# One graph kernel, its stage between layers rebuilt: the destination's factor in the one-hot matrix

**Trace summary.** How to read it: one execution, slowest core, us unless ns; L and a number is a source line. 1 busy time by engine, 2 the same in 40 slices (tenths; PEclk the granted TensorE clock), 3 DMA queues, 4 the chain that set the end, 5 groups by cost and what they waited for, 6 DMA issues and landing times. The chain is left out here.

```text
span 4341.2 us, 106325 instructions
## 1 busy us (share of the span) xinstructions
PE 3300.4 (76%) x21755; PEld 2649.1 (61%) x21755; DVE 3067.6 (71%) x10262; ACT 1840.1 (42%) x4408; POOL 2910.8 (67%) x3005
## 2 busy tenths in 40 slices
PE   5899994888887777767777767777677777677775
PEld 4898883555556666546666556566566666565663
DVE  3666667777776777776777777777767777777777
ACT  3344443555544443434344344344434334443433
POOL 1777764777753777746777737777367777377774
PEclk8899997999988999989999989999899999899997
DMA  5677663666652555535555535555355554355552
GB/s 153 209 208 208 205 176 102 190 194 196 193 162 74 155 156 154 155 100 153 155 156 155 152 99 156 155 156 154 95 156 155 156 155 143 106 156 155 156 154 88
DMA packets 387496, 668.04 MB, mean 154 GB/s; under 512 B 73118, under 2 KB 213228, under 8 KB 387321
## 3 DMA queue, kind: packets, MB, share of 16 engines
q0 software_dynamic: 140960, 385.28, 30.4%
q1 hardware_dynamic: 230681, 254.24, 19.3%
q10 hardware_dynamic: 15808, 28.06, 1.7%
HBM read 609.56 MB, written 57.74 MB: 154 GB/s over the span
## 5 line engine op out<-in xcount | busy, mean ns | idle before, releaser
L210 POOL DMA_INDIRECT xg<-gcn_table,idx x2080 | 2001.0, 962 | 931.0 <-issue 492.4
L1074 PE MATMUL ps<-S,ring_b 128*128 128x128 f32 x8320 | 1350.0, 285 | 638.3 <-ACT ring_b L1105 633.1
L1074 PEld LDWEIGHTS ps<-S,ring_b 128*128 128x128 f32 x8320 | 1137.3, 191 | 1052.7 <-ACT ring_b L1105 511.2
L1105 ACT ACTIVATE ring_b<-ring_a,dinv_src 128x256 f32<-128x256 f32 x2080 | 1057.4, 508 | 1617.8 <-DVE ring_a L1151 1617.6
L1151 DVE TENSOR_TENSOR ring_a<-ps,xg 128x256 f32<-128x256 f32 x2080 | 874.5, 420 | 614.0 <-DMA xg<-gcn_table,idx 569.5
L1064 PE MATMUL ps<-conv,attr_in 128*128 x4160 | 1254.6, 384 | 15.1 <-DMA attr_in<-attr_T 15.1
L1167 DVE TENSOR_TENSOR acc<-acc,ps 128x256 f32 x2080 | 862.8, 415 | 157.4 <-PE ps L1074 157.0
L1064 PEld LDWEIGHTS ps<-conv,attr_in 128*128 128x128 f32 x4160 | 640.6, 194 | 18.6 <-issue 16.2
L1147 DVE TENSOR_SCALAR S<-iota_f,dst_rel 128x128 f32<-128x128 f32 x2080 | 631.5, 304 | 0.3 <-issue 0.2
L210 POOL DMA_INDIRECT xg<-xl_table,idx x416 | 435.9, 1048 | 171.6 <-issue 112.5
L210 POOL DMA_INDIRECT xg<-x_l_rows,idx x416 | 400.9, 964 | 168.6 <-issue 113.7
(11 more groups left out here) (183 smaller groups left out, 3100.5 us busy)
## 6 DMA issues: line engine op xcount, KB each, us to landing
attr_in<-attr_T SPq DMA_DIRECT2D x520, 256.0 KB
acc<-xr_table SPq DMA_DIRECT2D x416, 128.0 KB
xg<-gcn_table,idx POOLq DMA_INDIRECT x2080
attr_T<-attr_out ACTq DMA_DIRECT2D x104, 256.0 KB
attr_in<-in_edge_attr SPq DMA_DIRECT2D x78, 256.0 KB
gcn_table<-stage SPq DMA_DIRECT2D x130, 128.0 KB, 1.7
xg<-x_l_rows,idx POOLq DMA_INDIRECT x416
xg<-xl_table,idx POOLq DMA_INDIRECT x416
```

The costliest lines, as they stand in the source:

```text
L210: pool.indirect_dma_start(xg[:, c, 0:width], None, table, bass.IndirectOffsetOnAxis(ap=idx[:, c:c + 1], axis=0)).then_inc(arrived[g], 16)
L1074: last = nc.tensor.matmul(o[:, a * P:a * P + P], ring_b[:, c % RING, a * P:a * P + P], S[:, c % RING, :], start=True, stop=True)
L1105: nc.scalar.activation(ring_b[:, c % RING, :], ring_a[:, c % RING, :], ACT.Relu, scale=dinv_src[:, ds(k * NC + c, 1)]).then_inc(c_msg, 1)
```

**Timings so far.**

| what | us |
|---|---|
| median of 3 runs (lowest, highest) | 4347.27 (4345.19, 4352.08) |
| span of the profiled execution | 4341.2 |
| last gather of layer 1 issued to first of layer 2, GpSimd idle | 64.35 |
| last sum of layer 5 added to `acc` | at 4285.1 |
| end of that execution | at 4341.2 |
| busy TensorE, VectorE, ScalarE, GpSimd | 3300.4, 3067.6, 1840.1, 2910.8 |

**Reference program.**

```python
deg = zeros(n).at[row].add(1.0) + 1.0
dinv = deg ** (-0.5)
norm = (dinv[row] * dinv[col])[:, None]
for l in range(5):
    xl = h @ W[l] + b[l]
    ee = edge_attr @ We[l] + be[l]
    msg = norm * relu(xl[row] + ee)
    agg = zeros_like(xl).at[col].add(msg)
    conv = agg + relu(xl + root[l]) / deg[:, None]
    hbn = (conv - conv.mean(0)) * rsqrt(conv.var(0) + 1e-5) * gamma[l] + beta[l]
    if l < 4:
        hbn = relu(hbn)
    h = hbn + h
out = layernorm(x1 + h)
```

**Patch.**

- The one-hot matrix is made by one `scalar_tensor_tensor`, which also multiplies it by a slice of `dinv_b`, so `acc` needs no multiplication behind the loop; the statistics read the sums as they are.
- The root term moves from the table stage into the edge loop: table rows come back from HBM, one tile of 128 nodes per 16 edge tiles, through VectorE, ScalarE and TensorE (against the identity).
- The table's matmuls read `hT` itself in eight PSUM banks, without the copy; scale, shift and update go in blocks of 512 nodes, shared by VectorE and ScalarE.
- Edge tiles are taken in the order of the edges. The gathers are unrolled, one semaphore for each of 16 slots, and `acc` is zeroed by GpSimd. The layers are unrolled, too.
- The last stage adds x1 on GpSimd ahead of the last layer's gathers and transposes both summands into one PSUM tile.

```diff
+                def in_order(to, columns):
+                    return nc.vector.tensor_copy(to.rearrange("p (c k) -> p c k", c=NC),
+                                                 columns.rearrange("p (k c) -> p c k", c=NC))
+
+                in_order(src_s, src_idx[:, 0:NT])
+                in_order(dst_s, dst_rel[:])
+                in_order(dinv_s, dinv_src[:])
+                nc.vector.memset(base_s[:, NT:NT + 2], 0)
+                in_order(base_s[:, 0:NT], base_i[:])
+                dve.wait_ge(lw_in, 80)
                 nc.vector.tensor_tensor(b_rows, b_rows, be_rows, ALU.add)
-
-
-        BN_LINKS = 5 * HALVES
-        GROUP = RING * P
-        node_tiles = fifths[:].rearrange("p s (a n) -> p s a n", a=HALVES)
+                nc.vector.tensor_tensor(be_rows, root_b, be_rows, ALU.subtract)
...
-                with pool.Fori(0, L) as l:
-                    gathers(pool, gcn_table, D, cidx_ready, cxg_in, l)
+                for l in range(L):
+                    if l > 0:
+                        for a in range(HALVES):
+                            pool.wait_ge(bn_update[a], l * NBLOCK)
+                    nc.gpsimd.memset(acc[:], 0.0).then_inc(acc_zero, 1)
+                    if l == L - 1:
+                        for j in range(NBLOCK):
+                            for a in range(HALVES):
+                                to = x1T[:, a, block_cols(j)]
+                                nc.gpsimd.tensor_tensor(to, to, hT[:, a, block_cols(j)], ALU.add).then_inc(x1_added, 1)
+                    for q in range(RING):
+                        pool.wait_ge(t_out[q], 16 * (l + 1) * stores(q))
+                    for t in range(NT):
+                        c = t % NC
+                        if t >= NC:
+                            pool.wait_ge(c_sum, of(l * NT + t - NC))
+                        pool.indirect_dma_start(xg[:, c, 0:D], None, gcn_table,
+                                                bass.IndirectOffsetOnAxis(ap=src_s[:, t:t + 1], axis=0)
+                                                ).then_inc(cxg_in[c], 16)
...
+                for l in range(L):
+                    def part(i, a):
+                        last = nc.tensor.matmul(ps[i % BANKS][:, 0:D], hT[:, a, tile_cols(i)], W_all[:, HALVES * l + a, :],
+                                                start=(a == 0), stop=(a == HALVES - 1))
+                        if a == HALVES - 1:
+                            last.then_inc(t_mm, 1)
+
+                    def updated(i, a):
+                        if l > 0 and i % 4 == 0:
+                            pe.wait_ge(bn_update[a], (l - 1) * NBLOCK + i // 4 + 1)
+
+                    for a in range(HALVES):
+                        for i in range(BANKS):
+                            updated(i, a)
+                            part(i, a)
+                    for i in range(BANKS, NROW):
+                        pe.wait_ge(t_row, l * NROW + i - BANKS + 1)
                         for a in range(HALVES):
...
+                            updated(i, a)
+                            part(i, a)
...
                     def edge_term(k, c):
                         n = (l * KT + k) * NC + c
-
-                        pe.wait_ge(cat_in[c // G], 16 * ((l) * KT + k + 1))
-                        nc.tensor.matmul(ps[c % RING][:, 0:D], attr_in[:, c // G, c % G, :],
-                                         We_all[:, ds(l, 1), :].rearrange("p i n -> p (i n)"),
+                        pe.wait_ge(cat_in[c // G], 16 * (l * KT + k + 1))
+                        pe.wait_ge(c_sum, reuse(n))
...
                         n = (l * KT + k) * NC + c
                         pe.wait_ge(c_msg, of(n))
                         pe.wait_ge(c_acc, reuse(n))
-                        o = ps[RING + c % RING]
+                        o = ps[RING + c % 2]
                         for a in range(HALVES):
                             last = nc.tensor.matmul(o[:, a * P:a * P + P], ring_b[:, c % RING, a * P:a * P + P],
                                                     S[:, c % RING, :], start=True, stop=True)
                         last.then_inc(c_mm, 1)
...
-                    pipelined(pe, [(3, edge_term), (0, sums)])
+                    def root_sums(k, c):
+                        if c == 10 and not (isinstance(k, int) and k >= NROW):
+                            pe.wait_ge(r_msg, l * NROW + k + 1)
+                            for a in range(HALVES):
+                                last = nc.tensor.matmul(ps[6][:, a * P:a * P + P], root_msg[:, a * P:a * P + P], ident[:],
+                                                        start=True, stop=True)
+                            last.then_inc(r_mm, 1)
+
...
+                for i in range(NROW):
+                    if i >= BANKS:
+                        pe.wait_ge(f_row, i - BANKS + 1)
+                    for a in range(HALVES):
+                        if i % 4 == 0:
+                            pe.wait_ge(bn_norm[a], (L - 1) * NBLOCK + i // 4 + 1)
+                            pe.wait_ge(x1_added, HALVES * (i // 4) + a + 1)
+                        o = ps[i % BANKS][:, a * P:a * P + P]
+                        nc.tensor.matmul(o, acc[:, a, tile_cols(i)], ident[:], start=True, stop=False)
+                        last = nc.tensor.matmul(o, x1T[:, a, tile_cols(i)], ident[:], start=False, stop=True)
+                    last.then_inc(f_T, 1)
...
+                for l in range(L):
                     def message(k, c):
                         wait_apart(act, c_sum, of((l * KT + k) * NC + c))
-
                         nc.scalar.activation(ring_b[:, c % RING, :], ring_a[:, c % RING, :], ACT.Relu,
-                                             scale=dinv_src[:, ds(k * NC + c, 1)]).then_inc(c_msg, 1)
-
-                    pipelined(act, [(0, message)])
+                                             scale=dinv_s[:, ds(k * NC + c, 1)]).then_inc(c_msg, 1)
+
+                    def ahead(k, c):
+                        pass
+
+                    def root_message(k, c):
+                        if c == 8 and not (isinstance(k, int) and k >= NROW):
+                            wait_apart(act, r_sum, l * NROW + k + 1)
+                            nc.scalar.activation(root_msg, root_sum, ACT.Relu,
+                                                 scale=invdeg_n[:, ds(k, 1)]).then_inc(r_msg, 1)
+
...
+                        act.wait_ge(bn_mean, HALVES * l + a + 1)
+                        nc.scalar.activation(bn(a, SD), bn(a, VAR), ACT.Sqrt, bias=eps[:]).then_inc(bn_sd, 1)
+
+                    def norm(a, j):
+                        to = acc[:, a, block_cols(j)]
+                        nc.scalar.activation(to, to, ACT.Identity, scale=bn(a, SCALE), bias=bn(a, SHIFT)
+                                             ).then_inc(bn_norm[a], 1)
+
+                    act.wait_ge(bn_shift, HALVES * (l + 1))
+                    for j in range(EARLY):
+                        norm(1, j)
+                    for j in range(EARLY, NBLOCK):
+                        if l == 0 and j == EARLY:
+                            act.wait_ge(bn_norm[0], l * NBLOCK + EARLY)
+                        norm(0, j)
...
+                for l in range(L):
+                    def rows(i):
+                        q = i % RING
+                        dve.wait_ge(t_mm, l * NROW + i + 1)
+                        if l * stores(q) + i // RING > 0:
+                            dve.wait_ge(t_out[q], 16 * (l * stores(q) + i // RING))
+                        nc.vector.tensor_tensor(rows_out[:, q, :], ps[i % BANKS][:, 0:D], b_all[:, l, :],
+                                                ALU.add).then_inc(t_row, 1)
+
+                    def update(a, j):
+                        to = hT[:, a, block_cols(j)]
+                        dve.wait_ge(bn_norm[a], (l - 1) * NBLOCK + j + 1)
+                        nc.vector.scalar_tensor_tensor(to, acc[:, a, block_cols(j)], 0.0, to,
+                                                       ALU.max, ALU.add).then_inc(bn_update[a], 1)
+
+                    if l > 0:
+                        for a in range(HALVES):
+                            for j in range(EARLY):
+                                update(a, j)
+                    for j in range(NBLOCK):
+                        tiles_j = range(4 * j, min(NROW, 4 * j + 4))
+                        for i in tiles_j:
+                            if l > 0 and j + EARLY < NBLOCK and i % 2 == 0:
+                                update(i // 2 % 2, j + EARLY)
+                            rows(i)
 
                     def add_rows(k, c):
...
+                        n = (l * KT + k) * NC + c
                         dve.wait_ge(c_mm, reuse(n))
-                        nc.vector.tensor_scalar(S[:, c % RING, :], iota_f[:], dst_rel[:, ds(k * NC + c, 1)], None,
-                                                ALU.is_equal)
+                        nc.vector.scalar_tensor_tensor(S[:, c % RING, :], iota_f[:], dst_s[:, ds(k * NC + c, 1)],
```

(157 more changed lines are left out.)

189 lines of the change are left out of this document (74 added, 115 removed).

**Forecast.** The prediction took the gathers, 1.266 us each, to bound an unchanged loop. Savings outside it of 63 + 4 + 3 + 19 = 89 us, of which 85 were kept, gave 4262 us, range 4225 to 4325.

**Outcome.** Run time went up by 5.7%.

The kernel after takes 4596.12 us (median of four runs, 4590.6 to 4598.3), the kernel before 4347.9 us beside it. The ratio is 1.0573, with a 95% interval from 1.0558 to 1.0588: 248 us slower, where 85 us faster was forecast.

What follows compares the result with a forecast made beforehand.

Steps and rivals of the forecast that it cites:

- The loop stays as it is: Edge loop inside a layer: gathers bound it, and the added dinv in S and two root operations per 16 tiles fit VectorE's slack.
- The rival: Edge loop: 16 more register loads, two-source S or a waiting gather cost 0.08 us a tile, 166 us, 4428 us; slower 0.12.
- The stages: Between layers, GpSimd's 64.35 us without issuing shrinks to 43 us, last gather to first, giving back 21 us in three transitions.
- the 5 us ahead of the last sum: First term of the 43 us between layers: from last gather until last sum, one slot to wait for instead of four.
- Ahead of layer 5: Transition where GpSimd also adds x1 in 14 blocks, some 19 us: about 60 us in all, 4 us given back.
- The end: Behind the last sum: 40 us instead of 56.1, and 3 us less before it, 19 us given back.
- the beginning: Ahead of layer 1: perhaps 3 us given back.
- 3 x 21 + 4 + 3 + 19 = 89: Total gain in us: three transitions between layers, then ahead of layer 5, ahead of layer 1, and the end; 85 kept.

**Why the prediction was wrong.**

**The main cause.** The changed kernel is slower because a register load of 16 window starts, added once in 16 edge tiles (a chunk), begins two columns behind a multiple of 16 and takes 3.65 us instead of 1.10 us; VectorE stands still for it, TensorE runs dry for 4.4 us, and its granted clock then falls from 1.00 to 0.50 of 2.4 GHz for 6 us. With nothing changed but the start of that load (from a shifted copy of the row) the kernel took 4229.01 us instead of 4596.12 us, which is 2.75% faster than the kernel before (ratio 0.9725, 0.9708 to 0.9741). With the load left as it was and TensorE kept busy through the stall, by eight matmuls whose result nobody reads, it took 4375.88 us. So about 220 us of the 367 us come from the fallen clock and about 147 us from the stall itself. A clock a little below 1.00 cost nothing that can be seen where no stall was left: with the load started at a multiple of 16 the clock was 0.95 (2100 to 2400 us) at 4229.01 us, and with the second load left out it was 1.00 at 4230.59 us.

**"The loop stays as it is": the step that failed.** The prediction held that what is added to the edge loop fits into VectorE's slack, and put its cost at nothing without a price for the added load. Before, a chunk of 16 tiles took 16 x 1.266 = 20.3 us, set by the gathers. VectorE could do a tile in 0.86 us (between two sums in the trace before, the first two lines below), 13.8 us a chunk, and its one load took 1.1 us, so it had some 5 us of slack a chunk. After, a tile takes it 0.925 us (between two sums in the trace after, the last two lines), and a chunk needs 16 x 0.925 = 14.8 us, 3.84 + 1.07 us of gaps for loads and about 1.3 us for the root term: 21 us, over the 20 us of 16 gathers at 1.25 us.

```profile
1909.79 0.41 DVE L1167 TENSOR_TENSOR acc<-acc,ps 128x256 f32 x1
1910.65 0.41 DVE L1167 TENSOR_TENSOR acc<-acc,ps 128x256 f32 x1
```

```profile
2302.18 0.41 DVE L1261 TENSOR_TENSOR acc<-acc,ps 128x256 f32 x1
2303.11 0.41 DVE L1261 TENSOR_TENSOR acc<-acc,ps 128x256 f32 x1
```

Waits for TensorE at half its clock make 23.1 us of it (601.4 us of the second loop over 26 chunks). That is 68.2 us a layer and 341 us in all. The term missing from the sum was the load's price; only the count of loads was seen. The trace before had a row with 1.10 us for a load, and at that price, measured with the load started at a multiple of 16, the loop is as forecast (529.8 us for the first, 534.4 us before). No row of the trace before shows the 3.65 us of a load that starts elsewhere.

**The rival was named and priced too low.** The prediction's way to a slower kernel was a loop slowed by 16 more register loads and the two-source `S`, at 0.08 us a tile, 166 us, with a chance of 0.12. It was the right place, and 0.164 us a tile (341.1 us over 2080 tiles). But 0.08 us a tile is 1.3 us a chunk, and the load alone took 3.65 us. Of the rival's parts the load decided: with the one-source compare put back and both loads kept the kernel still took 4552.78 us, only 43 us less, and without the second load, `S` still from two sources, 4230.59 us. The falling clock, the larger part of the loss, was not in it.

**The stages were right.** From last sum to first gather the forecast was 38 us (43 less the 5 us ahead of the last sum); measured were 38.6, 37.8 and 37.8 us, where 56.2 to 56.6 us had been. With the load started at a multiple of 16 GpSimd's pause between gathers into layer 2 is 35.72 + 5.64 + 2.14 = 43.5 us against the forecast 43. Ahead of layer 5 x1 is added in 14.18 us where 19 had been estimated, and the stage took 50.6 us instead of 57.8. The end fell from 56.1 to 44.2 us, where 40 was forecast; the beginning gave 19.5 us instead of 3, since the table of layer 1 starts at 1341.37 instead of 1353.31 us and its 100 matmuls take 21.82 us. Some 10 us of these 19.5 may be scatter of single executions: in the variants of the changed kernel, nearly the same up to there, the first gather of layer 1 stood anywhere from 1365.8 to 1376.2 us. In all 93.4 us came from outside the loops, where 3 x 21 + 4 + 3 + 19 = 89 had been forecast, some 3 us a layer of it for the end of the loops. So the forecast of 4262 us was near the time of the kernel with its load started at a multiple of 16, 4229 us. Of the 33 us between them about half lies in the beginning, where scatter has a part, and most of the rest in the loops, which gave back more than the 3 us a layer (the first took 529.8 us against 534.4 us before).

**How much slack a stall needs.** With the long load put into the kernel before, and nothing else, it took 4487.88 us, 142 us more, although by the sum of its work and its loads VectorE would have needed only 18.8 us of the 20.3 us of a chunk. Such a sum misses what a stall does to the next engine: there, too, the clock of TensorE was 0.51 for 5.4 us behind one stall, and 0.85 over 400 us, where it had been 1.00. How its 142 us divide between stall and clock is not shown, since in that kernel TensorE was not kept busy.

**What stays open.** Why the load is long was not taken apart further: it is shown that the start two columns on makes it 3.65 us and the start at a multiple of 16 makes it 1.10 us, with 16 numbers both times. It is not the copy that makes it short: a copy read two columns behind a multiple of 16, in the kernel before, took 3.63 us. Other starts and other counts were not tried. The split into 220 and 147 us comes from a run that also gave TensorE eight more matmuls a chunk; it is a bound on the clock's part from below as far as these cost something.

**What to carry to other kernels.**

Price each register load of a loop by its own row in the sequencer's view, and let its first element lie where the fast ones of the trace begin; a shifted copy of 416 integers turned a loss of 5.7% into a gain of 2.75% here. When an engine shows idle time that ends by "issue", look at its sequencer's rows and at their share in the chain that ended last. And when a loop has slack on average, ask whether it comes in one piece: a stall of 4.4 us a chunk cost TensorE half its clock for the next 6 us, which no sum of busy times shows.

**What the runs showed of the hardware that was not expected.**

- A load of 16 registers from one SBUF row took 1.10 us (0.069 us a register) from columns that are multiples of 16, and 3.65 us (0.228 us a register) two columns further on, in the loop and in the last chunk of a layer behind it (3.64 us); a copy of the row, shifted so that the same numbers begin at a multiple of 16, brought it back to 1.10 us. The Trainium skill, "Runtime: NRT & Kernel Launch", section "Instruction fetch mechanics", puts a load of registers at about 200 ns a register even for bulk, but it speaks there of loads that the runtime makes from HBM. For these loads from SBUF the trace shows 0.228 us, near that figure, from the one start, and 0.069 us from the other.
- TensorE's granted clock was 1.00 ahead of a pause of 4.44 us, 0.50 (1.2 GHz) in the 6.1 us behind it and then 1.00 again; with matmuls filling that pause it was 1.00 over 400 us. The Trainium skill, "TensorE: Matmul & The Clock Gate", Part 1, says that "the default state is throttled, and activity releases the throttle"; the trace agrees: 0.50 behind the pause, 1.00 where the pause was filled.
- Matmuls whose result nobody reads made the kernel 220 us faster, 4596.12 to 4375.88 us.
